# Four slots for the second reading of x, ScalarE's row lots behind its pairs, and unrolled transfers in the tail of a graph layer

## The edit

The second reading of x gets four slots of its own (`XS = 4`), so a load is issued four pairs ahead. ScalarE scales its four lots after its last pair, where some were done between the pairs. From pair 42 on SyncE issues one lot, then one pair's store, then one load, in turn; before, it issued two lots ahead of pair 42 and one ahead of each further pair. GpSimd clears all parts after its last pair. In the last block the loads of SyncE and the stores of GpSimd are written out with constant addresses in place of loops with register addresses and semaphore counts.

```diff
+        XS = 4
+        x_row = sb("x_row", [P, XS, 2, D], F32)
+        work = sb("work", [P, 2, 4 * D], F32)
...
+        def load_row(eng, pair):
+            s = pair % XS
+            at_least(eng, x_added, pair - XS + 1)
...
+        def store_pair(eng, pair):
+            s = pair % 2
+            eng.wait_ge(x_added, pair + 1)
...
-                load_row(0)
-                load_row(1)
-                lots = 0
-                for pair in range(PAIRS):
-                    if pair >= MIXED:
-                        sp.wait_ge(norm_col, 1)
-                        while lots < 2 + pair - MIXED:
-                            store_lot(lots)
-                            lots += 1
-                    store_pair(pair)
-                    if pair + 2 < PAIRS:
-                        load_row(pair + 2)
-                for n in range(lots, len(DVE_LOTS)):
+                for pair in range(XS):
+                    load_row(sp, pair)
+                for pair in range(MIXED):
+                    store_pair(sp, pair)
+                    load_row(sp, pair + XS)
+                sp.wait_ge(norm_col, 1)
+                for n in range(len(DVE_LOTS)):
                     store_lot(n)
+                    pair = MIXED + n
+                    if pair < PAIRS:
+                        store_pair(sp, pair)
+                        if pair + XS < PAIRS:
+                            load_row(sp, pair + XS)
...
-                    if pair > MIXED and lots < len(ACT_LOTS) and PAIRS - pair <= 2 * (len(ACT_LOTS) - lots) and (
-                            lot_done(ACT_LOTS[lots]) <= pair + 2):
-                        scale(lots)
-                        lots += 1
-                for n in range(lots, len(ACT_LOTS)):
+                for n in range(len(ACT_LOTS)):
                     scale(n)
...
                 for pair in range(20, PAIRS):
                     add_x(pair)
-                    if pair == PAIRS - 3:
-                        clear(0)
-                clear(1)
-                clear(2)
+                for n in range(3):
+                    clear(n)
...
                 def step(i):
                     for n, (s0, s1) in enumerate(LOTS):
+                        node = i * (TILES * P) + (z.FOLD + s0) * P
                         at_least(sp, row_done, (i - 1) * TILES + s1)
-                        hold(sp, passed[0])
-                        sp.dma_start(row[:, s0:s1, :], dram["base_out"][ds(i * (TILES * P) + (z.FOLD + s0) * P, (s1 - s0) * P), :].rearrange(
+                        sp.dma_start(row[:, s0:s1, :], dram["base_out"][node:node + (s1 - s0) * P, :].rearrange(
                             "(t p) d -> p t d", p=P)).then_inc(row_in[n], 16)
-                step(0)
-                with sp.Fori(1, L + 1) as i:
+                for i in range(L + 1):
                     step(i)
...
-                with pool.Fori(0, L) as i:
+                for i in range(L):
                     for n, (s0, s1) in enumerate(LOTS):
                         store(i, n, s0, s1)
```

More of the change, by code:

```diff
@@ L164, in prepare @@
         src_norm = sb("src_norm", [P, z.NT], F32)
[L165 to L168, removed]
+        XS = 4
+        x_row = sb("x_row", [P, XS, 2, D], F32)
+        work = sb("work", [P, 2, 4 * D], F32)
+        h_t = work[:, 0, :].rearrange("p (s d) -> p s d", s=2)
+        base_row = work[:, 1, :].rearrange("p (s k d) -> p s k d", s=2, k=2)
         halves = rel_all[:, 0:PART * (D // 2)].rearrange("p (t d) -> p t d", t=PART)
@@ L227, in prepare @@
         ln_ready = sem("layernorm_ready")
-        x_row_in = [sem(f"x_row_in{n}") for n in range(2)]
+        x_row_in = [sem(f"x_row_in{n}") for n in range(XS)]
         bias_cut = sem("bias_cut")
@@ L247, in prepare @@
         assert 4 * PART < 62 and 82 <= 6 * PART
+        def load_row(eng, pair):
+            s = pair % XS
+            at_least(eng, x_added, pair - XS + 1)
+            if pair < PAIRS - 1:
+                eng.dma_start(x_row[:, s, :, :], io["x"][pair * (2 * P):(pair + 1) * (2 * P), :].rearrange(
+                    "(t p) d -> p t d", p=P)).then_inc(x_row_in[s], 16)
+            else:
+                eng.dma_start(x_row[:, s, 0, :], io["x"][pair * (2 * P):pair * (2 * P) + P, :]).then_inc(x_row_in[s], 16)
+                eng.dma_start(x_row[0:z.LAST, s, 1, :], io["x"][z.NP - P:z.N, :]).then_inc(x_row_in[s], 16)
+        def store_pair(eng, pair):
+            s = pair % 2
+            eng.wait_ge(x_added, pair + 1)
+            eng.dma_start(dram["base_out"][pair * (2 * P):(pair + 1) * (2 * P), :].rearrange("(t p) d -> p t d", p=P),
+                          base_row[:, s, :, :]).then_inc(row_out[s], 16)
         def lot_done(lot):
@@ L298, in _ @@
                 sp.dma_start(dram["typ_cols"], cols[2]).then_inc(stored, 16)
[L300 to L314, removed]
                 def store_lot(n):
@@ L448, in _ @@
                 turned_back(0)
-                left, lots = EARLY * PART, 0
+                left = EARLY * PART
                 for pair in range(PAIRS):
@@ L554, in add_x @@
                 def add_x(pair):
-                    s = pair % 2
+                    s, xs = pair % 2, pair % XS
                     pool.wait_ge(row_ready, pair + 1)
-                    pool.wait_ge(x_row_in[s], 16 * (pair // 2 + 1) + (16 if pair == PAIRS - 1 else 0))
-                    nc.gpsimd.tensor_tensor(base_row[:, s, :, :], base_row[:, s, :, :], x_row[:, s, :, :], ALU.add).then_inc(x_added, 1)
+                    pool.wait_ge(x_row_in[xs], 16 * (pair // XS + 1) + (16 if pair == PAIRS - 1 else 0))
+                    nc.gpsimd.tensor_tensor(base_row[:, s, :, :], base_row[:, s, :, :], x_row[:, xs, :, :], ALU.add).then_inc(x_added, 1)
                 def clear(n):
@@ L1359, in stage_5 @@
         row_out = [sem(f"final_stored{n}") for n in range(len(LOTS))]
-        passed = [sem(f"stage5_{n}_passed") for n in ("sp", "pool")]
         def over_tiles(eng, do, ahead=None, by=0):
@@ L1391, in store @@
                 def store(i, n, s0, s1):
+                    node = i * (TILES * P) + (z.FOLD + s0) * P
                     pool.wait_ge(row_done, i * TILES + s1)
-                    hold(pool, passed[1])
-                    pool.dma_start(out[ds(i * (TILES * P) + (z.FOLD + s0) * P, (s1 - s0) * P), :].rearrange("(t p) d -> p t d", p=P),
+                    pool.dma_start(out[node:node + (s1 - s0) * P, :].rearrange("(t p) d -> p t d", p=P),
                                    done_row[:, s0:s1, :]).then_inc(row_out[n], 16)
-                with pool.Fori(0, L) as i:
+                for i in range(L):
                     for n, (s0, s1) in enumerate(LOTS):
```

## The computation

```python
h = jnp.maximum(_layernorm(x, axis=-1), 0.0)
h_src = h_hc[src]
r_uv = r_hc[edge_type]
m = clifford_linear(h_src * r_uv, msg_w, msg_b)
gate = jax.nn.sigmoid(r_uv.reshape(r_uv.shape[0], -1) @ gate_w.T + gate_b)
m = m * gate[:, :, None]
norm = jnp.maximum(deg_src[src] * deg_dst[dst], 1.0) ** (-0.5)
m = m * norm[:, None, None]
h_agg = jax.ops.segment_sum(m, dst, num_segments=num_nodes)
h_out = clifford_linear(h_hc + h_agg, upd_w, upd_b)
out = x + h_out.reshape(num_nodes, -1)
```

## Baseline

| | us |
|---|---|
| median of 3 runs | 2347.69 (2347.68 to 2347.81) |
| the profiled execution's own time | 2348.42 |
| its span | 2346.7 |
| first block ends, first instruction of the edge loop's block | about 294 |
| first instruction of the last block | about 2285 |

### Its profile

The page is one execution under the profiler, slowest core; times in us unless marked ns, Lnnn a source line. Parts: engine busy times, 40 slices in busy tenths (PEclk is TensorE's granted clock), DMA queues, the critical chain, the costliest instruction groups (busy, mean ns, idle before and its releaser), DMA issues. The chain is left out here.

```text
span 2346.7 us, 55502 instructions
## 1 busy us (share of the span) xinstructions
PE 2241.1 (96%) x18731; PEld 2190.0 (93%) x18731; DVE 2023.2 (86%) x2734; ACT 1880.0 (80%) x2577; POOL 1646.6 (70%) x1711
## 2 busy tenths in 40 slices
PE   5899389999999999999999999999999999999999
PEld 4789289999999999999999999999999999999987
DVE  8898678888888888888888888888888888888877
ACT  6875478888888888888888888888888888888875
POOL 7733577777777777777777777777777777777731
PEclk9899689999999999999999999999999999999999
DMA  9244944554555555555555555555555555555536
GB/s 311 90 148 146 288 129 132 132 132 132 132 130 138 141 137 139 141 141 138 141 140 138 140 141 140 139 141 137 139 140 137 137 140 137 136 139 139 135 84 208
DMA packets 262813, 340.68 MB, mean 145 GB/s; under 512 B 35381, under 2 KB 210835, under 8 KB 262767
## 3 DMA queue, kind: packets, MB, share of 16 engines
q0 software_dynamic: 76768, 212.01, 34.3%
q1 hardware_dynamic: 180415, 122.83, 17.9%
q10 hardware_dynamic: 5584, 5.24, 0.8%
HBM read 299.66 MB, written 40.29 MB: 145 GB/s over the span
## 5 line engine op out<-in xcount | busy, mean ns | idle before, releaser
L956 POOL DMA_INDIRECT hrow<-h_tab,idx x1563 | 1478.5, 946 | 491.5 <-issue 463.0
L1105 PE MATMUL ps_rel<-table,one 128*128 128x258 f32 x12504 | 1610.2, 285 | 27.5 <-ACT one L1023 23.2
L1105 PEld LDWEIGHTS ps_rel<-table,one 128*128 128x128 f32 x12504 | 1544.8, 190 | 33.1 <-issue 30.7
L1015 ACT ACTIVATE one<-typ_b,rel_id 128x768 fp32r<-128x768 f16 x783 | 675.6, 929 | 2.9 <-DMA typ_b<-typ_row 2.9
L1219 DVE TENSOR_TENSOR ps_rel<-ps_rel,hrow 128x771 f32<-128x771 f32 x521 | 503.6, 967 | 191.4 <-PE ps_rel L1105 168.7
L1008 ACT CAST high<-ps_rel 128x771 fp32r<-128x771 f32 x521 | 419.5, 805 | 307.1 <-DVE ps_rel L1219 306.9
L1023 ACT ACTIVATE one<-one 128x2304 fp32r<-128x2304 f32 x261 | 557.3, 2135 | 0.0
L1225 DVE TENSOR_TENSOR low<-ps_rel,high 128x771 fp32r<-128x771 f32 x521 | 500.1, 960 | 40.5 <-ACT high L1008 23.6
L1124 PE MATMUL ps_sum<-high,member 128*128 128x258 f32 x1563 | 396.7, 282 | 2.4 <-DVE acc L1239 2.4
L1124 PE MATMUL ps_sum<-low,member 128*128 128x258 f32 x1563 | 395.9, 282 | 0.0
L1124 PEld LDWEIGHTS ps_sum<-high,member 128*128 128x128 f32 x1563 | 296.4, 190 | 2.6 <-issue 2.6
(11 more groups left out here) (140 smaller groups left out, 987.9 us busy)
## 6 DMA issues: line engine op xcount, KB each, us to landing
typ_b<-typ_row SPq DMA_DIRECT2D x261, 192.0 KB
hrow<-h_tab,idx POOLq DMA_INDIRECT x1563
base_out<-work SPq DMA_DIRECT2D x49, 256.0 KB, 2.1
work<-in_x SPq DMA_DIRECT2D x48, 256.0 KB, 2.9
acc<-in_x SPq DMA_DIRECT2D x6, 1792.0 KB, 15.3
h_tab<-acc SPq DMA_DIRECT2D x10, 899.5 KB, 10.5
acc<-base_out SPq DMA_DIRECT2D x50, 128.0 KB
out<-acc SPq DMA_DIRECT2D x50, 128.0 KB
```

What stands on the lines that cost most here:

```text
L956: nc.gpsimd.indirect_dma_start(rows, None, dram[table], bass.IndirectOffsetOnAxis(ap=index, axis=0)).then_inc(landed, 16)
L1015: last = nc.scalar.activation(one[:, g, k, :].rearrange("p (r n) -> p r n", r=TRI), typ_b[:, g, :, 0:2 * P], ACT.Abs, bias=t["rel_id"][:, ...
L1105: mm = nc.tensor.matmul(ps_rel[q % 2][:, m, 0:z.DM], one[:, g, k, col:col + P], t["table"][:, k, a, :], start=(k == 0 and a == 0), stop=(k ...
```

## Expected

DMA traffic was taken as the bound before the edge loop: 16.0 MB at 320 GB/s, 50 us from 236.8 us, ending at 286.8 in place of 291.1, gain 4.3 us, unrolling about 0. Forecast 2343.3 us, 8 in 10 between 2340.3 and 2346.5.

## On the chip

Run time stayed within half a per cent, up by 0.20%.

| kernel | median of unprofiled runs, us | against the kernel before |
|---|---|---|
| before, beside the changed one | 2348.11 (13 runs) | 1 |
| changed | 2353.64 (2351.78 to 2356.64, 13 runs) | 1.0020, 95% interval 1.0013 to 1.0027 |

The change makes the kernel slower by 0.2%, 4.7 us by the ratio (the two medians are 5.5 us apart). The forecast was 4.3 us faster.

A forecast was written before the change was run, and what follows sets the result against it.

The forecast's parts named there:

- The DMA engines are the limit, and the block ends when the last lot has landed: From about 236 us, before the edge loop: DMA engines full in nearly every stretch, last byte near 291 us before the change.
- The engines are full, so the 16 MB take 50 us at 320 GB/s: Hand-over to the edge loop: 16.0 MB from 236.8 us, last byte at about 287 us, gain 4.3 us.
- The weak place at 275 us: 275 to 280 us before the change: 207 GB/s, as SyncE sits at a pair's store with finished lots behind it.
- ScalarE's rows are through by about 260 us: Before the edge loop: ScalarE's lots, 2.9 us each, start by about 260 us and are ready while a backlog remains.
- Two loads move ahead: Second reading of x: two loads (0.5 MB) move ahead of the first lot, where engines are at 155 GB/s.
- Unrolling the tail gives about 0: Last block: unrolling gives about 0; VectorE's 3.6 us wait was outside the loop already, TensorE sets the rest.
- a way to a slower kernel: Hand-over: rows and ScalarE's lots come 10 us later, last lots land near 297 us, time 2353 us; slower chance 0.06.

## Review

### Why the prediction was wrong

**The main cause.** The 4.7 us (ratio to the kernel before, timed beside, 1.0020, interval 1.0013 to 1.0027) come from ScalarE's four lots having been moved behind all its pairs. Moved alone in the kernel before, they made it 1.0024 times as long (1.0014 to 1.0034); with them put back in the changed kernel, its ratio fell to 0.9996 (0.9986 to 1.0006). They cost that much because of a hold that nothing else covers. While VectorE runs its scalings back to back, one of GpSimd's additions of x (that of the pair of tiles 44, 1.28 us in the median) takes 12.14 us and ends 1.1 us after the last scaling. SyncE works in order and has the store of that pair next, so VectorE's finished lots are not issued, and ScalarE's lots, the only ones that another engine issues, are not made yet. The DMA engines move 1.1 MB in the 10 us from 245 us, where they move 3.2 MB at 320 GB/s: a hole of 6.5 us. With the scalings in a form that takes longer (0.47 us in place of 0.345, a second input from PSUM), no addition took over 1.46 us, and the ratio was 0.9992 (0.9983 to 1.0001). Either part undone removes the loss, so it takes both: the hold, and nothing to fill it.

SyncE's new order has a share in it. With its old order alone put back in the changed kernel, where one more lot goes ahead of the waiting store, the hole was 2.9 us and the ratio 1.0001 (0.9992 to 1.0011), although ScalarE's lots stayed behind all pairs. The kernel before with ScalarE's lots moved alone has that order too and still lost: its hole was 3.6 us, and it has 1.8 us more in a second weak place, where GpSimd's first clear of 7.62 us stands ahead of its last two additions. The kernel before has only such a second place (207 GB/s from 275 us, 1.8 us), and the changed kernel only the hole. These are estimates at 320 GB/s, each from one profile.

The Trainium skill, on the page "SBUF — State Buffer", section "SBUF: two separate sides", calls the port pair that GpSimd shares with VectorE's two-port modes an exclusive lock, which the one that starts first holds for its whole instruction. The traces agree on who blocks whom, in both directions: in the kernel with pauses in VectorE, a cast of 262 elements took 5.37 us beside GpSimd's clears. They differ on how long: the addition that began at 241.21 waited through some 40 scalings of 0.34 us, not for the end of one. The Trainium skill, on the page "VectorE: DVE Perf Modes", section "What auto-detection actually checks", names a single source and a destination both in SBUF as a condition of the two-port form; the held additions beside `tensor_scalar` and the free ones beside the form with an input in PSUM fit that.

**Step by step.**

- "The DMA engines are the limit, and the block ends when the last lot has landed": right for the kernel before. In the changed kernel GpSimd's last clears, which wait for late lots, ended 0.4 us before the next block started, about level with the landing of the last lot. In one profile without the held addition the traffic ended at about 290.1, 3.7 us before the next block, and the clears again 0.4 us before it, so there the clears set the end and took part of the gain. Giving ScalarE the last four lots in that form of the kernel took the clears off the end, but the traffic still ended 60 us after the first scaling, no earlier than without (57.1 and 59.8), and it gained nothing (ratio 0.9990 beside 0.9992).
- "The engines are full, so the 16 MB take 50 us at 320 GB/s": this step failed. It took VectorE's finished lots for available because they were ready, though SyncE alone issues them and stood at the store of a pair for 11.3 us. The weak place at 275 us went, as forecast, and a larger one came at 245 us. The forecast put the last byte 286.8 - 233.3 = 53.5 us after the first scaling; it came after about 63.4 us. 6.5 us of the 9.9 us are the hole. About 1.7 us are a run-out that the forecast left out: before, it put the last byte at 291.1, and the traffic ended near 292.8. The remaining 1.7 us are put down to the rate, by difference: from 275 to 290 us it was 286, 302 and 285 GB/s. Even without a hole the last byte came 57.1 and 59.8 us after the first scaling, in two profiles, beside 59.5 us in the kernel before. The forecast had picked 320 from stretches of 289 to 339. The 16.0 MB take 55 us at the one and 47 us at the other, so that this choice decided even the sign of its gain of 4.3 us.
- "ScalarE's rows are through by about 260 us": 264.8 in the changed kernel, 33.0 us after the first scaling, as the rows wait for the held pair; 27.9 to 28.5 us after it where nothing was held.
- "Two loads move ahead": they did, and the addition of pair 44 began 8.7 us earlier than before (241.21 in place of 249.88). It ended at the same point, just behind VectorE's run, so that the new slots gave nothing there.
- "Unrolling the tail gives about 0": right, 61.6 us in place of 61.5.
- The forecast had named a way to a slower kernel: each pair's store sits behind a lot, so that rows and ScalarE's lots come late and the DMA engines run dry. It had the right shape and the wrong agent. Pair stores landed 5.3 us after issue in the median; it was the addition ahead of the store that was late. It was priced at 2353 us, within 1 us of what was measured, but given a small chance, 0.06; that the price came so near is luck, as it was counted for another wait. The kernel before already had an addition of 3.17 us where the others take 1.28, ending 1.1 us after VectorE's run: the sign was in the trace, and I took it for a late load alone.

**What stays open.** Two additions that began early in the changed kernel's run of scalings got in after one scaling (1.39 and 1.45 us, each stretching one scaling to 1.36 us), and the one at 241.21 did not. No run here tells why. None separates whether the second input, its place in PSUM or the slower pace of that form frees GpSimd. Nor does any show why the DMA rate is lower late in the changed kernel; ScalarE's and SyncE's queues are both full of lots then, but no run separated that from the rest.

### What to carry to other kernels

Before an engine's work is moved off a queue, ask what the DMA engines will be given while the in-order queue that remains stands at its slowest wait; here a second queue was the cover for an 11 us stand-still of SyncE. A single long maximum in a group whose median is short, ending just behind another engine's run, may be a hold. Here it lasted to the end of that run wherever it began (241.21 or 249.88), so an earlier start gained nothing: price it by the end of the run. A gain that is worked out from total bytes over a rate needs the rate's range carried through, as 289 to 339 GB/s is 47 to 55 us for 16 MB.

### What the runs showed of the hardware

- A GpSimd addition from SBUF was held for the remainder of a run of `tensor_scalar` on VectorE (12.14 us in place of 1.28), across lot boundaries at which VectorE had no unmet wait. Beside `scalar_tensor_tensor` with one input in PSUM, busy for 27.5 us on end, the longest addition took 1.46 us.
- The reverse is as costly: beside two GpSimd memsets (11.70 us together), two VectorE operations of 0.3 us took 5.37 and 3.16 us, and 21 scalings took 12.85 us where one memset of 7.63 us fell among them.
- The slower form of the scaling (0.47 us in place of 0.345, 70 times, a run of 27.5 us in place of 20.5) did not lengthen the kernel: 0.9992 (0.9983 to 1.0001) of the kernel before.
